# Two attention stages as one program of sixteen batch passes, with the weight split inside it

## The diff under test

- `split_weights` and the barriers are gone. One `Plan` orders both stages as sixteen batch passes, 0 to 7 of stage 1 and 8 to 15 of stage 2. `stage(j)` picks the constants of a pass.
- The four matrices of stage 1 are split one by one at the start (items `wr`, `wh`, `wlo`, `ws`) in buffers that lie over `vh`, `probs` and `added`; the third is not begun before the first projection. The four of stage 2 are split in 16 pieces of 128 rows beside batches 0 to 3 (`fr`, `fh`, `fl`, `fs`), in the buffer of the input tiles.
- `w_split` is laid out [8, 2, P, NG, DM] in place of [8, 2, NG, P, NG, P]: a load of the query or key weights takes 512-byte runs in place of 2 KB, a load of the value or output weights takes 8 KB in place of 512 bytes.
- The buffers of stage 2 that stage 1 has not (query work, three more exp buffers, four more sum buffers, biases, gate weights) lie over stage 1's context buffers. So their first use waits for the last reads there.
- The zero and one rows of the score stack are written by memset for stage 1 alone; for stage 2 DMAs copy them over (`cz`, `co`), after the last scores of a parity.
- The buffer for the rows of maxima (`mrow`) has two places in both stages; it had four in stage 2.

```diff
+    def weights(self):
+
+        for w in range(4):
+            at = -70 + 8 * w
+            begun = ("pq", 0, 0, 0) if w == 2 else None
+            self.add(("wr", w), "sp", 0.7, at, [("wlo", w - 1), begun])
+            self.add(("wh", w), "act", 2.3, at, [("wr", w), ("ws", w - 2)])
+            self.add(("wlo", w), "dve", 2.3, at, [("wh", w), ("wlo", w - 1)])
+            self.add(("ws", w), "sp", 1.4, at, [("wlo", w)])
+        for c in range(4 * NG):
+            j, at = c // NG, c // NG * TURN + PHASES[0].AT["split"] + 3 * (c % NG)
+            self.add(("fr", c), "sp", 0.7, at, [("fl", c - 2), ("tr", j + 1, 1, NG - 1)])
+            self.add(("fh", c), "act", 0.65, at, [("fr", c), ("fs", c - 1)])
+            self.add(("fl", c), "dve", 1, at, [("fh", c), ("fl", c - 1)])
+            self.add(("fs", c), "sp", 1.4, at, [("fl", c)])
...
+    def change(self):
+
+        whole = PHASES[0].KC - 1
+        used = [("vp", TT * B - 1, whole), ("pk", NG * B - 1, 1, whole)]
+        at = TURN * (B - 1)
+        self.add(("fi", 0), "sp", 2, at + 28, used)
+        self.add(("fb", 0), "dve", 2, at + 28, [("fi", 0), ("cd", 0)])
+        for i in range(2):
+            last = STEPS * (NG * B - 1 + i) - 1
+            self.add(("cz", i), "sp", 0.7, last + 1, [("S", last, PHASES[0].G - 1)])
+            self.add(("co", i), "sp", 2.6, last + 1, [("cz", i)])
...
-        nm = sb("nm", [P, G * TT])
-        mrow = sb("mrow", [TT, G, P], F32R)
+        nm = sb("nm", [P, F.G * TT])
+        mrow = sb("mrow", [TT, 2, P], F32R)
...
+                    elif kind == "cz":
+                        last = STEPS * (NG * B - 1 + g) - 1
+
+                        sp.wait_ge(scored, X.scores(last, X.G - 1))
+                        sp.dma_start(stack[F.MROW:P, g, 0:8:2, :].bitcast(F32), stack[F.MROW:P, g, 1:8:2, :].bitcast(F32)).then_inc(cleared[g], 16)
...
                         for what in range(2):
                             for part in range(2):
-                                sp.dma_start(wqk[:, what, part].bitcast(F32), w_split[ph.W + what, part, g % NG]).then_inc(w_loaded, 16)
+                                sp.dma_start(wqk[:, what, part].bitcast(F32), w_split[ph.W + what, part][:, :, g % NG * P:(g % NG + 1) * P]).then_inc(w_loaded, 16)
...
+                        elif T % TT and ffn:
+
+                            act.wait_ge(weighed, TURN * B)
+                            wait_full(act, ("sm", HALVES * B - 1))
+                        elif e == 0 and T == 0:
+
+                            for w in range(4):
+                                act.wait_ge(w_stored[w], 32)
+                        elif e == 0 and h == HALVES * B:
+
+                            wait_full(act, ("sm", h - 2), ("sm", h - 1))
+                        elif e == 0 and h == HALVES * B + 1:
+
+                            wait_full(act, ("op", TT * B - 1))
...
-    w_split = nc.dram_tensor("w_split", [8, 2, NG, P, NG, P], F32).ap()
+    w_split = nc.dram_tensor("w_split", [8, 2, P, NG, DM], F32).ap()
     x1 = nc.dram_tensor("x_after_xattn", [B, N, DM], F32).ap()
-    split_weights(nc, weights, w_split)
-    attention_phase(nc, Phase(False), x, ctxT, w_split, xattn_bo, g_xattn, x1, {})
-    attention_phase(nc, Phase(True), x1, None, w_split, bp, g_ffn, out,
-                    dict(bq=bq, bk=bk, bv=bv, wg=wg, bg=bg, temp=temp, emb=emb))
+    attention(nc, x, x1, out, ctxT, weights, w_split,
+              dict(g_xattn=g_xattn, g_ffn=g_ffn, bo_x=xattn_bo, bq=bq, bk=bk, bv=bv, bo_f=bp, wg=wg, bg=bg, temp=temp, emb=emb))
```

More of the change, by code:

```diff
@@ L92, in ring_prior, with copied, stage, batch @@
         s, head = divmod(m, self.G)
-        return s + s // (TT - 1) + 1, head
+        return s + s // (TT - 1) + 1 + TURN * self.first, head
+    def copied(self, g, e):
+        return g // 2 + 1 if e < PHASES[0].G else (g - NG * B) // 2 + 1
 AT = (dict(p=[2.5, 18.6, 35.2, 51.9], over=7.4, mx0=3, mxn=3, ctx=[-3.6, 18.6, 24.7, 31.5], load=[5.4, 36.9], norm=[10, 28.5],
-           turned=[20.8, 34.5], out=[63.1, 58.9], xr=43),
-      dict(p=[2, 18.6, 36, 50], over=6.5, mx0=0.4, mxn=9, load=[4, 27], norm=[8, 29], turned=[25, 36.6], out=[61, 67], xr=49))
+           turned=[20.8, 34.5], out=[63.1, 58.9], xr=43, split=39, off={}),
+      dict(p=[2, 18.6, 36, 50], over=6.5, mx0=0.4, mxn=9, load=[4, 27], norm=[8, 29], turned=[25, 36.6], out=[61, 67], xr=49, off={}))
+PHASES = Phase(False), Phase(True)
+def stage(j):
+    return PHASES[j >= B]
+BATCH_HAS = {kind: n for n, kinds in (
+    (1, ("xl", "cx", "cxl", "ln", "la", "lb", "l2", "tr", "tra", "trl", "wv", "wo", "xr")), (2, ("gm",)),
+    (NG, ("wl", "pq", "pk", "pqa", "pka", "pql", "pkl", "ss", "ssa", "s2", "s3", "s3p", "sd", "mx", "mxr", "mt", "ml", "md")),
+    (TT, ("vp", "vpe", "gt", "hs", "hsl", "op", "ope", "xb", "st", "xq")), (HALVES, ("sm", "sma", "ev", "cp")),
+    (TURN, ("S", "ex", "ad", "PV"))) for kind in kinds}
+def batch(it):
+    return it[1] // BATCH_HAS[it[0]] if it[0] in BATCH_HAS else 0
 class Plan:
-    def __init__(self, ph):
-        self.ph, self.work, self.step = ph, {}, {}
-        for j in range(B):
+    def __init__(self):
+        self.work, self.step = {}, {}
+        self.weights()
+        for j in range(2 * B):
             self.load(j)
@@ L178, in project @@
         before = (g - 1) * STEPS - 1
-        after = [(kind, g, n) for n in range(2) for kind in (last, "pkl")] + [("S", before, ph.G - 1)]
+        after = [(kind, g, n) for n in range(2) for kind in (last, "pkl")] + [("S", before, stage((g - 2) // NG).G - 1)]
         for e in range(ph.G):
-            self.add(("sd", g, e), "sp", 0.63 * 6, max(at + over, before) + 0.1 * e, after + [("sd", g - 1, ph.G - 1), ("sd", g, e - 1)])
+            self.add(("sd", g, e), "sp", 0.63 * 6, max(at + over, before) + 0.1 * e, after + [("sd", g - 1, last_head), ("sd", g, e - 1)] + [("co", g - NG * B)])
     def maxima(self, g):
-        ph = self.ph
+        ph = stage(g // NG)
+        last_g = stage((g - 1) // NG)
         step, each = (g - 1) * STEPS + ph.AT["mx0"], ph.AT["mxn"] / ph.G
@@ L311, in run @@
                 for x in range(RING):
-                    if not alone and busy[x] and Order.taker(self.ph, busy[x]) == it:
+                    if not alone and busy[x] and Order.taker(busy[x]) == it:
                         busy[x], freed[x] = None, now
@@ L350, in __init__ @@
             if it in emptied:
-                engine = "act" if it[0] in by_act else "dve"
+                engine = "act" if it[0] == "pqa" or (it[0] == "vpe" and not stage(batch(it)).ffn) else "dve"
                 counts[engine] += 1
@@ L364, in taker @@
     @staticmethod
[L365 to L376, removed]
-    with ExitStack() as ctx:
[L378 to L420, removed]
@@ L423, in attention_phase, with taker @@
[L423 to L429, removed]
-        sb = lambda name, shape, dt=F32: ctx.enter_context(nc.sbuf_tensor(pre + name, shape, dt))
-        made = []
-        def shared(name, shape, other, other_shape):
-            with nc.sbuf_tensor(pre + name, shape, F32) as first:
-                pass
-            second = sb(other, other_shape, F32R)
-            return first, second
+    def taker(unit):
+        return ("pqa" if unit[0] == "pq" and stage(batch(unit)).ffn else Order.TAKER[unit[0]],) + unit[1:]
@@ L440, in sem, with of, attention @@
+    def of(self, *kinds, stages=PHASES):
+        return {it: n + 1 for n, it in enumerate(x for x in self.items if x[0] in kinds and stage(batch(x)) in stages)}
+def attention(nc, x, x1, out, ctxT, weights, w_split, small):
+    X, F = PHASES
+    KC = X.KC
+    NCOPY = 6 * 16
+    with ExitStack() as ctx:
+        sb = lambda name, shape, dt=F32: ctx.enter_context(nc.sbuf_tensor(name, shape, dt))
+        made = []
         def sem(name):
-            made.append(ctx.enter_context(nc.semaphore(pre + name)))
+            made.append(ctx.enter_context(nc.semaphore(name)))
@@ L442, in sem, with earlier @@
             return made[-1]
+        def earlier(*tensors):
+            with ExitStack() as place:
+                return [place.enter_context(nc.sbuf_tensor(name, shape, dt)) for name, shape, dt in tensors]
+        xs_parts, = earlier(("xs_parts", [P, TT // 2, DM], F32R))
         xs = sb("xs", [P, TT // 2, DM])
@@ L599, in attention_phase @@
+        w_stored = [sem(f"w_stored{i}") for i in range(4)]
+        fw_in = [sem(f"fw_in{i}") for i in range(2)]
+        fw_hi_ok, fw_lo_ok, fw_stored = (sem(n) for n in ("fw_hi_ok", "fw_lo_ok", "fw_stored"))
         xs_loaded = [sem(f"xs_loaded{i}") for i in range(4)]
@@ L637, in wait_emptied, with wait_stacked, wait_rows, rows @@
             eng.wait_ge(emptied[who], n)
-        def wait_copied(eng, g):
-            for e in range(G):
-                eng.wait_ge(stacked[g % 2][e], NCOPY * (g // 2 + 1))
-        def rows(x, j, tiles):
-            return x[j:j + 1].rearrange("a (t p) d -> p (a t) d", p=P)[:, tiles, :]
+        def wait_stacked(eng, g, heads):
```

(9 more changed lines are left out.)

488 lines of the change are left out of this document (287 added, 201 removed).

## The program it belongs to

```python
def reference(x, ctx_768, g_xattn, g_ffn, ...):          # x [8,1024,512], ctx [8,1024,384], all f32
    # stage 1: cross attention, 8 heads of 64
    y = layernorm(x); q = y @ Wq; k = ctx @ Wk; v = ctx @ Wv
    x = x + tanh(g_xattn) * (softmax(q k^T / 8) v @ Wo + bo)
    # stage 2: self attention, 16 heads of 32, unit-length queries
    y = layernorm(x); q, k, v = y @ W.T + b
    q = (q / |q| + query_embedding) * softplus(temperature)
    h = softmax(q k^T / sqrt(32)) v
    # per token: softmax gates from h, the best three of 15, a factor for the row
    x = x + tanh(g_ffn) * (h * gate(h) @ Wp.T + bp)
    return x
```

## Where the time went without the edit

| | us |
|---|---|
| median of 3 runs | 5398.33 |
| lowest, highest | 5398.06, 5402.42 |
| the profiled execution | 5395.54 |
| its span in the profile | 5393.5 |

### One profiled run, no edit

The page is one execution under the profiler, slowest core; times in us unless marked ns, Lnnn a source line. Parts: engine busy times, 40 slices in busy tenths (PEclk is TensorE's granted clock), DMA queues, the critical chain, the costliest instruction groups (busy, mean ns, idle before and its releaser), DMA issues.

```text
span 5393.5 us, 67274 instructions
## 1 busy us (share of the span) xinstructions
PE 4848.6 (90%) x21696; PEld 2764.4 (51%) x21696; DVE 3092.1 (57%) x3782; ACT 2605.5 (48%) x4665; POOL 3365.4 (62%) x2676
## 2 busy tenths in 40 slices
PE   1899999999999999969899998998898998889998
PEld 1455555555555556444454464554554554545644
DVE  2464646464546464456766666756757656666653
ACT  2343434343434343425645636646546455456354
POOL 1364646465656465617848747847767578487487
PEclk9899999999999999979999999999999999999999
DMA  8435353534353434141232223132232222222320
GB/s 251 113 83 133 83 133 83 133 83 133 83 133 83 133 83 125 48 119 49 73 87 61 65 81 81 43 99 66 74 84 61 76 76 71 86 61 65 91 51 24
DMA packets 337078, 479.99 MB, mean 89 GB/s; under 512 B 32736, under 2 KB 198112, under 8 KB 336736
## 3 DMA queue, kind: packets, MB, share of 16 engines
q1 hardware_dynamic: 336736, 475.71, 33.5%
HBM read 223.14 MB, written 50.33 MB: 51 GB/s over the span
## 4 chain that ended last, share of the span: by engine, by line
PE 42%; DVE 7%; issue 4%; ACT 2%; POOL 1%; DMA 0%; SPq 0%; ACTq 0%; POOLq 0%; DVEq 0%
PE f_aux L793 13%; PE f_aux L851 9%; PE f_acc L891 8%; PE f_scores L874 7%; DVE f_nm L1147 4%; PE f_aux L903 2%; PE f_aux L912 1%; DVE f_rs L1097 1%; PE f_aux L833 1%; POOL f_added L773 1%; PE f_aux L811 1%; ACT f_probs L1030 1%; SPq L712 0%; ACT f_xs L960 0%; DVE f_st L1092 0%
## 5 line engine op out<-in xcount | busy, mean ns | idle before, releaser
L773 POOL TENSOR_TENSOR f_added<-f_added,f_probs 128x512 f32<-128x512 f32 x1536 | 1921.0, 1294 | 291.4 <-PE f_acc L891 248.4
L1147 DVE TENSOR_REDUCE f_nm<-f_aux 128x1 f32<-128x1024 f32 x1024 | 1224.1, 1220 | 698.4 <-PE f_aux L851 695.8
L773 POOL TENSOR_TENSOR x_added<-x_added,x_probs 128x512 f32<-128x512 f32 x896 | 1127.0, 1293 | 737.2 <-PE x_acc L891 506.4
L1030 ACT ACTIVATE f_probs<-f_scores 128x512 f32<-128x512 f32 x1792 | 968.8, 598 | 569.7 <-PE f_scores L874 518.7
L1147 DVE TENSOR_REDUCE x_nm<-x_aux 128x1 f32<-128x1024 f32 x512 | 619.2, 1222 | 489.3 <-PE x_aux L851 488.6
L874 PE MATMUL f_scores<-f_stack 128*128 128x512 f32 x2048 | 738.5, 431 | 99.7 <-ACT f_probs L1030 92.7
L851 PE MATMUL f_aux<-f_stack 96*128 96x512 f32 x2048 | 697.0, 432 | 113.5 <-DVE f_nm L1147 102.0
L1030 ACT ACTIVATE x_probs<-x_scores 128x512 f32<-128x512 f32 x896 | 500.9, 595 | 510.5 <-PE x_scores L874 488.6
L874 PE MATMUL x_scores<-x_stack 128*128 128x512 f32 x2048 | 615.9, 412 | 4.8 <-ACT x_probs L1030 4.8
L874 PEld LDWEIGHTS f_scores<-f_stack 128*128 128x128 f32 x2048 | 383.6, 195 | 414.9 <-ACT f_probs L1030 168.2
L851 PEld LDWEIGHTS f_aux<-f_stack 96*128 96x128 f32 x2048 | 355.9, 195 | 456.3 <-DVE f_nm L1147 262.0
(11 more groups left out here) (166 smaller groups left out, 5745.2 us busy)
## 6 DMA issues: line engine op xcount, KB each, us to landing
x_wqk<-w_split SPq DMA_DIRECT2D x128, 256.0 KB, 3.5
x_wvo<-w_split SPq DMA_DIRECT2D x32, 1024.0 KB, 9.5
x_stack<-x_cq_hi SPq DMA_DIRECT2D x128, 256.0 KB, 5.0
x_stack<-x_ck_hi SPq DMA_DIRECT2D x128, 256.0 KB, 5.0
f_wqk<-w_split SPq DMA_DIRECT2D x128, 256.0 KB, 3.6
f_wvo<-w_split SPq DMA_DIRECT2D x32, 1024.0 KB, 9.3
f_stack<-f_cq_hi SPq DMA_DIRECT2D x256, 128.0 KB, 2.4
f_stack<-f_ck_hi SPq DMA_DIRECT2D x256, 128.0 KB, 2.4
```

Of the source, the lines that this page charges most:

```text
L773: pool.tensor_tensor(onto, onto, exp_buffer(T, e), ALU.add).then_inc(added_ok, 1)
L1030: act.activation(exp_buffer(T, e), scores[:, u % SCORES, :], ACT.Exp, scale=ph.SCALE).then_inc(probs_ok, 1)
L1147: dve.tensor_reduce(nm[:, e * TT + t:e * TT + t + 1], keys, axis=AX.X, op=ALU.max, negate=True).then_inc(emptied["dve"], 1)
```

## Measured

New time over old: 0.9683, so faster.

The changed kernel takes 5230.35 us (median of 4 runs, 5227.53 to 5233.06) against 5400.38 us before, a ratio of 0.9683 with a 95% interval of 0.9666 to 0.9700: 170 us less. The forecast was 5255 us in a range of 5210 to 5300.

A forecast was written before the change was run, and what follows sets the result against it. The prediction took PE to bound the steps of both stages, with gains only in the stretches without steps. 5398 less 62 at the start and 80 at the seam gave 5256, said as 5255 us, range 5210 to 5300.

The forecast's parts named there:

- The start: Before the first projection: two matrices instead of eight stand ahead, 108 us fall to 35 to 40; net gain 62 us.
- the charge of 8 us: Stretch before the first step: the other two matrices share DMA engines already 67% busy there; 8 us taken off the gain.
- The seam: Between stages, 175 us without attention product: PE's 113.40 busy us move beside steps, about 95 at full clock; net gain 80 us.
- new waits: Seam: clearing the stack by DMA, 32 maxima in the last group, and sums ending before overlaid buffers fill cost some 10 us.
- Stage 2's idle time: Seam: PE's idle time in stage 2 takes in some of the moved work, worth 10 us.
- The split beside the batches: Batches 0 to 3 of stage 1: splitting stage 2's weights there uses half-idle ACT and DVE; nothing charged in the sum.
- the two terms of the sum: Whole kernel: 62 us net at the start and 80 us net at the seam, taken from 5398 us.
- The risks that were named: Stage 2's 32 groups each lose over 4.7 us to fewer maxima rows, 512-byte weight loads or worse order: 5410 us or more; slower 0.03.

The follow-up runs named there:

- the seam closed again: Changed kernel, but the first load of stage 2's first batch waits until stage 1's last tile is stored; no barrier or memsets return: 5280.65 us.
- the three programs with the same layout: The kernel before, with only the layout of the split weights changed to the new one: 5339.69 us, ratio 0.9896.

## Review

### Why the prediction was right in its range and missed a term

**The main cause.** Two stretches in which PE had no attention step and much idle time were filled. At the start six of the eight weight matrices no longer stand ahead of the first projection. With all eight split ahead again, the kernel took 5271.8 us in place of 5230.35, and the first attention product came at 183.8 us in place of 133.7. At the seam the preparation of stage 2's first batch runs beside the last batch of stage 1. With the first load of stage 2 held until stage 1 was stored, and no barrier put back, the kernel took 5280.65 us. These two are worth 41 and 50 us of the 170, each taken out alone. The third part had no place in the sum: the new layout of the split weights. With the old layout put back in the changed kernel it took 5261.7 us, so the layout is worth 31 us there. Given to the kernel before by itself it gained 58 us (5339.7 us against 5398.1).

The same runs can be set in a row, each with one part more: 5398.1 us for the kernel before, 5339.7 with the new layout, 5271.8 with both stages in one program and still all weights split ahead, 5230.35 with the split moved beside the batches. The steps are 58, 68 and 41 us. The share of a part thus depends on what is there already, of the layout above all: while eight matrices stand ahead of the first product, the new layout brings it 13.9 us forward, and while two do, the old one is no slower (130.0 us against 133.7). One line of the scheduler, by which POOL's running sum is ordered behind the first product of its half only, may be worth something too: with it put back the median was 13 us longer, but the intervals overlap.

**The start: right, with errors that nearly cancel.** The forecast took the 108 us before PE's first instruction down to 35 to 40 us before the first projection, and charged 8 us for the other two matrices sharing the DMA engines; net 62 us. Measured: the first weight projection at 48.0 us against 114.6 before, and from there to the first attention product 85.7 us against 84.9. So the count began 6.6 us too early, as the first projection came at 114.6 and not at 108, the weight path took 8 to 13 us more than estimated, and the charge of 8 us was 0.8. The net is 65.8 us, and that it comes so near to 62 is in part luck. On that path the two 1 MB loads landed 7.2 and 8.8 us after their issue, with loads of the context and the input issued beside them, where the first load of the kernel before landed in 5.3; and the first matrix lay ready for 3.6 us more before ScalarE, which had taken a piece of the context first, began to split it.

**The seam: right in mechanism and nearly in size.** The forecast said that PE's 113.4 busy us at a granted clock of 0.74 would shrink to 95 us beside the steps, that the idle time would go, that new waits would cost 10 us and that idle time of stage 2 would take in 10; net 80 us. From the first product of stage 1's last batch to the first of stage 2, the time fell from 364.6 to 286.8 us, 77.8 us, and stage 2's first batch gave 5.3 back: 72.5 us. Over both stretches, 53.7 of these are idle time (100.5 us before, 46.8 now) and 18.8 are busy time (643.0 us to 624.2). The two have to be taken together, as some 46 matmuls moved from the first to the second. The 18.8 us are what the forecast had, 113.4 to 95, though its own working does not give it: 113.4 x 0.74 / 0.98 is 86 us. That scaling takes the low clock to hold for the same share of PE's busy time as of the whole stretch of 175 us. It held for 91 us of the stretch, about half, but PE was busy in only 45 of these, four tenths of its 113. The new waits came out about as forecast: 11.0 us of idle time are left up to stage 2's first product. Stage 2's idle time took in 3 us in place of 10 (38.9 us to 35.8 in its first batch), and that is most of what is missing from the 80. TensorE was granted 1.2 GHz for 91 us up to stage 2's first product before and for 14 us now; with the seam closed again for 77 us. As a mean that is a granted clock of 0.88 before and 0.98 now. The Trainium skill, *TensorE: Matmul & The Clock Gate*, "What's actually happening", says that the low clock is the default state and activity releases it. The seam agrees with the second part. The first part is not seen here: in the kernel before the profile shows a granted clock of 1.00 for the first 114.6 us, in which PE was busy for 3.7.

**The split beside the batches: right.** It was forecast to cost nothing. Taking it away made batches 0 to 6 of stage 1 only 1.8 us shorter.

**The step that was missed: the layout was left out of the sum and named only as a risk.** The time came 25 us under the forecast, and the two terms of the sum were 4 us too small and 7.5 too large, so the terms do not explain it; the 31 us of the layout, priced at nothing, do. The forecast saw that loads of query and key weights go down to 512-byte runs, and named that as the way to a slower kernel. It passed over the other half of the same edit, that value and output weights go from 512 bytes to 8 KB. With that half alone in the kernel before, the whole took 5341.9 us, and stage 2's six middle batches took 2235 us, as with both halves (2231 us), against 2259 us.

In stage 1 PE waited for the landing of these loads themselves, 9.1 us over seven batches. A load landed in 9.3 to 9.5 us (median) and now lands in 6.9, and the wait is gone. In stage 2 PE did not wait for them, but for what their issue held up. At one boundary it cost SyncE 3.1 us to issue the two loads, so a store behind them went out late; the load of the next input had to wait for that store to land, and VectorE stood in its queue with the copy that PE needed behind it. The gap of 2.1 to 3.1 us ahead of the first product of six batches, 15 us in sum, is 0.4 to 2.3 us in sum in all six profiles with the new layout, and was back (15.1 us) with the old one in the changed kernel. The rest of the 26 us by which the six batches are shorter is mostly busy time that follows the granted clock, and is not shown to be the layout's.

The risks that were named are real but small, or nothing: with 512-byte query and key loads, batches 0 to 6 of stage 1 took 1874.5 us, and 1862.7 us with 2 KB; and the six middle batches of stage 2 took no longer in the changed kernel (2232.6 us), with half the buffer for maxima rows, than with the layout alone changed (2231.4 us).

**What stays open.** Batches 0 to 6 of stage 1 take 1886 us in the one program and 1874.5 us in the three programs with the same layout. Neither the split beside them nor the line of the scheduler explains these 12 us. 4.6 of them are idle time, in which PE waits for ScalarE, and which order of the plan makes those waits longer was not tested. The other 7.2 are busy time, with more matmuls in the stretch and more of it at the lower clock. Nor was the effect of the 512-byte query and key loads measured in the changed kernel by itself.

### What to carry to other kernels

Read where the steady work pauses, by windows of the one line that does it, and take the seam's price as idle time plus the busy time that it runs at a lower clock; only what is left after the moved work is paid at full clock comes back. When a change alters a layout in passing, price each load and store that it touches at its issue as well as at its landing, for here PE waited for the landing in one stage and for what the late issue had held up in the other. Undo each part alone, as here a part outside the purpose of the change was worth 31 of 170 us. And compare a wait before you compare idle time: between profiles with the same layout PE's idle time in six batches differed by 10 us, and the one wait by 2.

### What the runs showed of the hardware

- At one boundary two value-weight loads of 1 MB cost SyncE 0.80 us to issue with 8 KB runs, and 3.12 us with 512-byte runs (2.18 us in the changed kernel with the old layout). The 256 KB store issued right behind them took 0.44 us to issue, and 3.65 us (4.49 us) behind the 512-byte runs, with nothing changed in the store itself. The Trainium skill, *DMA: Bandwidth & Descriptors*, "Issuing engines are not separate DMA queues", calls the issuing sequencer's time usually small relative to the DMA. Here 3.12 us for two loads that land in 9.3 us each is the smaller part, but it was on the path.
- A median 1 MB load of these weights landed in 9.3 to 9.5 us with 512-byte runs and in 6.9 us with 8 KB. "Specifications" of the same page in the Trainium skill gives 512 bytes as the least transfer for line rate; the measured difference says that longer runs still paid here.
- Six batches of the same 9975 matmuls were busy on PE for 2019.8 to 2046.1 us in eight profiles, with 171 us at 1.2 GHz in the shortest and 225 in the longest. A difference of 10 us in busy time between two such profiles is not a finding about the code.
